# Queries and projections of four head pairs as half-height matmuls on the row tiles of the scores

### What does this kernel compute?

```python
q_hk  = (hidden_q @ Wq.T).reshape(b, s, H, K)
q_big = einsum('bshk,hkq->bshq', q_hk, w_kc_q)
q_r   = einsum('bshq,hqr->bhsr', q_big, W_qr)
k_r   = einsum('bld,hdr->bhlr', kv_rope, W_kr)
attn  = softmax(einsum('bhsr,bhlr->bhsl', q_r, k_r), axis=-1)
ctx_c = einsum('bhsl,bld->bhsd', attn, kv_rope)
out   = einsum('bhsd,hkd->bshk', ctx_c, w_kc_kv).reshape(b, s, H * K) @ Wo.T
x = x + out
x = x + ffn(layernorm(x))
```

### Which lines change?

In the passes i = 3 to 6, `queries(i + 1)` and `projections(i - 3)` become one function, `queries_and_projections(i)`. Each product over 128 rows is cut into one over the upper 64 rows and one over the lower 64, which add to the same result, and a query product is also cut by batch into 256 columns. Upper and lower products alternate as those of the scores do. The two that stand together go to different banks: batch 0 to `ctxb` and batch 1 to `foldb` for the queries, `proj0` and `proj1` for the projections. Then the halves change places: the upper rows add to what the lower rows have begun, and the other way round. Two new semaphores, `query_half` and `projection_half`, hold the second round of each until the first round is complete. So the order is: queries round 1, projections round 1, queries round 2, projections round 2, each of 4 products of 64 rows by 256 columns. The signal that the queries are done (`long_made`) comes after the third group.

`foldb` is now used by the queries as well, so the step begins only after `n_all` was copied out of it. ACT copies the queries in two pieces of 256 columns, batch 1 out of `foldb` and batch 0 out of `ctxb`.

```diff
+            def take_split_queries(p):
+                act.wait_ge(long_made, queries_count(p - 1))
+                act.activation(q_t[:, p % 2, 1, :], fold_bank[:, 0:S], ACT.Copy)
+                act.activation(q_t[:, p % 2, 0, :], ctx_bank[:, 0:S], ACT.Copy).then_inc(long_taken, 1)
...
-                take_queries(i + 1)
+                take_split_queries(i + 1)
...
+            def half_height(bank, stationary, moving, start, stop):
+                return pe.matmul(bank, stationary, moving, start=start, stop=stop, skip_group_check=True)
+
+            def queries_and_projections(i):
+
+                p, old = i + 1, i - 3
+                upper, lower = slice(0, 64), slice(64, P)
+                query_bank = [ctx_bank[:, 0:S], fold_bank[:, 0:S]]
+
+                def query_part(rows, t, b, start):
+                    return half_height(query_bank[b], m[rows, p, t, :], hq_t[rows, t, b, :], start, t == DT - 1 and not start)
+
+                def projection_part(rows, b, tt, start):
+                    return half_height(out_bank[b][:, tt * D:tt * D + D], ctx_t[rows, (TT * b + tt) * P:(TT * b + tt) * P + P],
+                                       n_all[rows, old, :], start and tt == 0, False)
+
+                pe.wait_ge(long_taken, contexts_count(i - 1))
+                pe.wait_ge(fold_taken, values_count(i - 1))
+                for t in range(DT):
+                    query_part(upper, t, 0, t == 0)
+                    last = query_part(lower, t, 1, t == 0)
+                last.then_inc(query_half, 1)
+                for tt in range(TT):
+                    projection_part(upper, 0, tt, old == 0)
+                    last = projection_part(lower, 1, tt, old == 0)
+                last.then_inc(projection_half, 1)
+                pe.wait_ge(query_half, old + 1)
+                for t in range(DT):
+                    query_part(upper, t, 1, False)
+                    last = query_part(lower, t, 0, False)
+                last.then_inc(long_made, 1)
+                pe.wait_ge(projection_half, old + 1)
+                for tt in range(TT):
+                    projection_part(upper, 1, tt, False)
+                    last = projection_part(lower, 0, tt, False)
+                last.then_inc(projected_count, 1)
...
-                queries(i + 1)
-                projections(i - 3)
+                queries_and_projections(i)
```

More of the change, by code:

```diff
@@ L251, in xattn_ffn_kernel @@
         projected_count = sem("projected_count")
+        query_half = sem("query_half")
+        projection_half = sem("projection_half")
         early_added = sem("early_added")
```

### What does the profiler show before the change?

How to read it: one execution, slowest core, us unless ns; L and a number is a source line. 1 busy time by engine, 2 the same in 40 slices (tenths; PEclk the granted TensorE clock), 3 DMA queues, 4 the chain that set the end, 5 groups by cost and what they waited for, 6 DMA issues and landing times.

```text
span 134.6 us, 2532 instructions
## 1 busy us (share of the span) xinstructions
PE 127.3 (95%) x910; PEld 90.5 (67%) x910; DVE 105.7 (79%) x159; ACT 75.5 (56%) x192; POOL 85.5 (64%) x126
## 2 busy tenths in 40 slices
PE   6989799999889999999999999999999999999992
PEld 6767589467657767666576676666675686766770
DVE  0387844999999684996999699699969799997092
ACT  4242643769459382937638475983976673544110
POOL 6507957969989939296957959677585643004240
PEclk9999999999999999999999999999999999999999
DMA  3899987999999799899989999999889980000004
GB/s 81 232 336 216 154 135 256 231 125 211 233 252 249 150 217 211 207 297 276 245 234 305 261 249 282 239 262 309 227 234 178 267 221 23 5 0 0 0 0 156
DMA packets 29132, 26.13 MB, mean 194 GB/s; under 512 B 17056, under 2 KB 20768, under 8 KB 29120
## 3 DMA queue, kind: packets, MB, share of 16 engines
q1 hardware_dynamic: 26992, 22.84, 69.3%
q0 software_dynamic: 1456, 2.77, 9.0%
q10 hardware_dynamic: 672, 0.36, 0.9%
HBM read 10.50 MB, written 0.52 MB: 82 GB/s over the span
## 4 chain that ended last, share of the span: by engine, by line
PE 75%; DVE 9%; ACT 8%; DMA 4%; SPq 1%; issue 1%; ACTq 0%; DVEq 0%
PE score L968 18%; PE ctxb L984 16%; PE ctxb L939 8%; PE proj L994 8%; ACT probs L451 6%; DVE neg_max L650 4%; PE score L1128 4%; DMA ctx_rows<-in_ctx_dram 4%; PE foldb L904 3%; PE foldb L919 3%; DVE turned L666 2%; PE score L1153 1%; PE score L1106 1%; PE foldb L1128 1%; PE ctxb L950 1%; DVE bulk L615 1%
## 5 line engine op out<-in xcount | busy, mean ns | idle before, releaser
L451 ACT ACTIVATE probs<-score,neg_max 128x512 f32<-128x512 f32 x64 | 43.2, 686 | 28.8 <-DVE neg_max L650 28.8
L389 POOL TENSOR_SCALAR probs<-probs,row_inv 128x512 f32<-128x512 f32 x64 | 43.9, 735 | 23.8 <-DVE row_inv L656 23.8
L650 DVE TENSOR_REDUCE neg_max<-score 128x2 f32<-128x1024 f32 x32 | 37.6, 1216 | 10.9 <-PE score L968 10.9
L968 PE MATMUL score<-k_t,q_t 64*128 64x256 f32 x256 | 32.7, 391 | 1.5 <-ACT probs L451 1.4
L666 DVE STREAM_TRANSPOSE turned<-probs 128x1024 f32<-128x1024 f32 x28 | 33.0, 1216 | 0.0
L968 PEld LDWEIGHTS score<-k_t,q_t 64*128 64x128 f32 x256 | 23.2, 186 | 8.9 <-ACT probs L451 3.7
L381 POOL DMA_DIRECT2D wo<-in_L_xattn_Wo_dram x32 | 28.0, 1019 | 0.0
L984 PE MATMUL ctxb<-spread,kv 128*64 128x256 f32 x192 | 22.0, 382 | 0.0
L984 PEld LDWEIGHTS ctxb<-spread,kv 128*64 128x64 f32 x192 | 13.3, 137 | 8.0 <-issue 2.0
L939 PE MATMUL ctxb<-hq_t,m 128*128 128x512 f32 x28 | 13.7, 611 | 0.0
L451 ACT ACTIVATION_READ_ACCUMULATOR probs<-score,neg_max 128x1 f32 x64 | 13.0, 203 | 0.0
(11 more groups left out here) (144 smaller groups left out, 149.3 us busy)
## 6 DMA issues: line engine op xcount, KB each, us to landing
spread<-turned SPq DMA_DIRECT2D x56, 256.0 KB, 5.5
wo<-in_L_xattn_Wo_dram POOLq DMA_DIRECT2D x32, 64.0 KB, 5.0
wq<-in_L_xattn_Wq_dram SPq DMA_DIRECT2D x1, 1280.0 KB, 13.7
bulk<-in_L_ffn_pweight_dram SPq DMA_DIRECT2D x2, 512.0 KB, 6.2
bulk<-in_L_ffn_nweight_dram SPq DMA_DIRECT2D x2, 512.0 KB, 7.2
bulk<-in_L_xattn_w_kc_q_dram SPq DMA_DIRECT2D x4, 192.0 KB, 8.7
wq<-in_L_xattn_Wq_dram SPq DMA_DIRECT2D x1, 512.0 KB, 7.4
wkv<-in_L_xattn_w_kc_kv_dram SPq DMA_DIRECT2D x1, 512.0 KB, 5.9
```

The costliest lines, as they stand in the source:

```text
L389: pool.tensor_scalar(p, p, row_inv[:, j:j + 1], 1.0, ALU.mult, ALU.mult).then_inc(norm_made, 1)
L451: act.activation(probs[:, j, :], score[u % 2][:, h, :], ACT.Exp, bias=neg_max[:, j:j + 1], accum_out=row_sum[:, j:j + 1]).then_inc(exp_mad ...
L650: dve.tensor_reduce(neg_max[:, j:j + 2], score[u % 2][:], axis=AX, op=ALU.max, negate=True)\
L968: product = pe.matmul(score[u % 2][:, h, half * S:half * S + S], q_t[rows, i % 2, b, tt * P:tt * P + P], k_t[rows, b, half * S:half * S + ...
```

### How fast was the old version?

| | |
|---|---|
| time, 3 runs, us | 136.69 (136.23 to 137.05) |
| time of the profiled execution, us | 136.4 |
| its span, first to last instruction, us | 134.6 |
| granted TensorE clock over the span | 0.998 |
| busy: DVE, ACT, POOL, us | 105.7, 75.5, 85.5 |
| four passes of the loop (i = 3 to 6) | start at 51.19, 62.72, 74.25, 85.78 us |

### What did the forecast say?

TensorE bounds the kernel, busy 127.3 of 134.6 us. Three passes saving 0.41 us each, less 0.05 in pass 6, give 1.2 us off; counted from 136.55 that is 135.4 us (chance 0.65), range 134.6 to 136.3.

### Faster or slower?

The edit saved 0.57% of the run time.

The changed kernel took 135.58 us (median of 20 runs) against 136.39 for the kernel before (20 runs beside them): 0.8 us less, ratio 0.9943 with a 95% interval of 0.992 to 0.9965. Forecast were 135.4 us and a change of 1.2 us. The medians are over all runs; the ratios leave out the slow ones (of the changed kernel 140.7 and 141.5 us, at a granted clock of 0.97 and 0.98). Two more comparisons of the same two kernels gave 0.9937 (0.9917 to 0.9956) and 0.9929 (0.9907 to 0.9951). So it is faster, by 0.8 to 1.0 us.

The account below looks back on a forecast made before the run.

Parts of the forecast that it names:

- Two borders of 0.2 us: TensorE, changes between full and half height around queries and projections: removing two saves 0.41 us in a pass.
- Streaming: TensorE's queries and projections: 3.45 us before, 3.44 as 16 pairs of 0.215 us; taken as no change.
- The loads of 187 ns: TensorE's weight loads between the scores, 12 becoming 32: covered by the matmul ahead, cost nothing.
- the prediction's picture: TensorE's half-height products: they run in pair slots of 0.215 us like the scores, with alternate halves and two banks.
- The new waits: TensorE's second rounds waiting for its own first rounds: 0.7 us of other work lies between, so cost nothing.
- Rival C: The two new TensorE waits act as full stops, 0.32 us each: 1.2 us slower in all, 137.8 us; chance 0.07.
- DVE's idle time of 0.28 us: Before the third score block's maxima: TensorE comes 0.41 us earlier, so DVE takes up 0.28 and is late by 0.13.
- The wait for `n_all` in pass 6: TensorE's queries wait 0.35 us for ACT's copy, plus 0.11 for a long slot: 0.46 us, so the pass gives -0.05.
- Rival A: The wait in pass 6 costs nothing: 4 x 0.41 = 1.65 us off, 134.9 us; chance 0.12.
- Rival B: End part: DVE's run after the last `wo` DMA stays, capping the gain at about 0.6 us: 136.0 us; chance 0.13.
- the sign given for it in the prediction: End part, DVE's idle time for `wo`: near 0.84 us if the forecast is right, 2 us if Rival B is.
- The sum: Whole kernel: 3 x 0.41 - 0.05 = 1.2 us off, for passes 3 to 5 and pass 6.

Follow-up runs that it names:

- the halves in blocks: Changed kernel with the two upper products first, then the two lower ones, in each group of four; ratio to the kernel before 0.997 (0.9941 to 0.9998).
- TensorE's old list: TensorE's order of work before the change: the kernel before, profiled twice, and it with ACT's two 1024-column operations behind the copies in pass 5, ratio 1.0012.
- rounds joined: Changed kernel with query round 2 right behind round 1, the same for the projections, nothing between; 138.11 us, ratio to the kernel before 1.0105.
- the queries halved only: Changed kernel with projections kept whole, at full height, between the two half-height query rounds; 137.14 us, ratio to the kernel before 1.0041.

### Why was the prediction right?

- Two borders of 0.2 us go in each pass: 0.41 us forecast, 0.39 measured in passes 3 to 5, and given back in full where two borders are left in.
- Streaming costs the same: the pairs run in slots of 0.215 us. The loads of 187 ns find their cover in the slots. By the rule of the Trainium skill (TensorE: Matmul & The Clock Gate, Part 3, What overlaps and what doesn't) the slots would have been 0.40 us, an estimate from the rows of the scores; no profile here shows that, not even the one with the halves in blocks. But the prediction's picture, pairs because upper and lower products alternate, was wrong: the blocks run nearly as fast.
- The new waits cost nothing, because another round lies between. Rival C had the right price (0.32 us each, 0.33 measured) and the wrong place.
- DVE's idle time of 0.28 us is gone. Before, the maxima started 1.21 us after the third block's scores (68.29 to 69.50), 0.11 of it the long first slot; so after a start at 67.89 they could begin at 68.99 and begin at 69.03. DVE is late by 0.04 us, not 0.13, and that reached nobody.
- The wait for `n_all` in pass 6: 0.46 us forecast; it is 0.31 of waiting (2.14 - 1.83) and 0.09 in a first slot of 0.30, so 0.40. Two of its terms were off and nearly cancel, which is luck: the copy ends 2.00 us into the pass, as before, with no lag from DVE (0.13 forecast), and TensorE starts 0.14 us after it (0.05 forecast). Pass 6 became 0.02 us longer, where 0.05 were forecast. Rival A is out: moving ACT's operations brought 0.42 us back.
- Rival B is out: from the contexts of pass 7 to the end are 30.4 to 30.5 us in all profiles. But the sign given for it in the prediction was wrong. DVE's idle time for `wo` is neither 0.84 nor 2 us, it is none:

```profile
105.55 0.69 DVE L628 STREAM_TRANSPOSE wo<-wo 128x512 f32<-128x512 f32 x1
```

The DMA was issued 0.9 us earlier (100.4 after, 101.3 before), and landed 4.9 us after its issue instead of 6.0. It took 6.0 us in all three profiles with TensorE's old list and 4.3 to 5.1 in all with the new one; why is not shown.

- That the time came within 0.2 us of the forecast is in part luck. The forecast counts from 136.55 us, and the kernel before had 136.39 in the comparison: counted from there it would have been 135.2. By the medians the change is 0.8 us, two thirds of the 1.2 forecast.
- The sum was 1.2 us; from pass 3 on the profiles show 1.08. The saving in a pass is 0.39 and not 0.41; besides, pass 7 and the end part are 0.06 us longer, for which no cause was sought. What lies between 1.08 and the 0.8 to 1.0 of the medians is no more than the start scatters and the intervals allow; whether anything else is in it stays open.

### What carries over to other kernels?

Look in TensorE's timeline at the distance from the last matmul of a group to the first of the next, and at the first slot behind it: when the shape goes between half and full height, 0.2 us lie there that no wait shows. Work of one shape put side by side saves them, if the halves' results can change banks with other work in between. Then look at what the merged step now waits for earlier than before; here one wait took all that one pass had saved, and reordering another engine gave it back in the profile.

### What did the runs show of the hardware?

- A border between 64-row and 128-row matmuls costs 0.10 us ahead and 0.10 in the first slot: in the kernel before, and at 53.44 to 53.75 and 55.67 to 55.99 in the kernel with the queries halved only.
- A wait of TensorE for its own last matmul, with nothing between, costs 0.33 us (rounds joined: 53.84, 54.28, 54.60); with 0.86 us of other matmuls between (the changed kernel, 66.16 and 67.02), nothing.
- Either half of the array can run ahead of the list within four products: with the halves in blocks the product written third started 0.01 us after the first and before the second, and from the next matmul on each half kept one matmul in 0.215 us.
